# State-space phase of a macaron block: from a loop over eight sequences to one straight stream of 64 units

## The diff under test

The loop over sequences is gone on all engines; all 64 units are issued as one straight stream of 2048 steps. The next sequence's input norm (`head`) runs in unit 5 of a sequence, and its first unit is prepared in unit 7; the final norms and merges run in unit 7 and in unit 0 of the next sequence. The normed input is kept in a tile of its own (`res_in`), and the merges are added straight onto x. `update` no longer waits for its own completion. In a step of VectorE's, update, convolution taps, `soft_lost` and `step_input` now stand between `state_input` and `scan`; gate and the norm's statistics stay behind the scan. Some helper steps move by one, and the unused path with GpSimd making inputs is deleted.

```diff
-        T_TURN = T_NORM + 3
+        T_TURN = T_NORM + 2
+        T_FIN = T_Z - 1
...
+        HEAD_UNIT = 5
+        def other_norm(n):
+            i, at = divmod(n, UNITS)
+            if at == UNITS - 1:
+                return ("final", i, 0)
+            if at == 0 and i > 0:
+                return ("final", i - 1, 1)
+            if at == HEAD_UNIT and i + 1 < B:
+                return ("head", i + 1, 0)
+            return None
...
 def update(n, g):
-    nc.vector.tensor_tensor(half, half, work("out", n, g)..., ALU.add).then_inc(updated, 1)
-    dve.wait_ge(updated, i * UPDATES + 2 * n + g + 1)
-    dve.sem_inc(read_mark(i, "out", n, g)[0], 1)
+    if at < 2 and i > 0 and g == 0:
+        dve.wait_ge(hn_ready, norm_place["final", i - 1, at] + 1)
+    nc.vector.tensor_tensor(res[:, n % 2, tiles, :], residual("unit", n, 0)[:, tiles, :],
+                            work("out", n, g)..., ALU.add).then_inc(read_of("out", n, g), 1)
...
 # VectorE, the order in a step
-with dve.Fori(0, B) as i:
-    normalise(link, tiles, res[:, 0, :, :])
-    link(nc.vector.tensor_copy(res[:, 1, :, :], res[:, 0, :, :]))
...
 for q in range(STEPS):
     state_input(q)
-    if t == T_NORM:
-        norm_moments(n + 1)
-    scan(q)
-    if t % STATE == SUM_LAG and q >= STATE:
-        gate(q // STATE - 1)
-    if n >= 1 and t in (T_UPDATE, T_UPDATE + 1):
-        update(n - 1, t - T_UPDATE)
-    if t == T_UPDATE + 1:
-        norm_stats(n + 1)
-    if n + 1 < UNITS:
-        if T_CONV <= t < T_CONV + HALVES * TAPS:
-            convolve(n + 1, *divmod(t - T_CONV, TAPS))
-    (soft_lost at +3, step_input at +7)
-gate(SUBS - 1)
-for g in range(2):
-    update(UNITS - 1, g)
-norm_stats(UNITS + 1)
-norm_moments(UNITS + 1)
-(merge of the sequence)
+    if more and t == T_NORM:
+        norm_moments(("unit", n + 1, 0))
+    if n >= 1 and t in (T_UPDATE, T_UPDATE + 1):
+        update(n - 1, t - T_UPDATE)
+    if more and T_CONV <= t < T_CONV + HALVES * TAPS:
+        convolve(n + 1, *divmod(t - T_CONV, TAPS))
+    if other is not None and t == T_FIN + 1:
+        norm_moments(other)
+    if other is not None and other[0] == "final" and t in (T_FIN + 7, T_FIN + 8):
+        merged(other[1:], t - T_FIN - 7)
+    for m, h, k in soft_steps(n, t):
+        if k == 4:
+            soft_lost(m, h)
+        if k == 8:
+            step_input(m, h)
+    scan(q)
+    if t % STATE == SUM_LAG and q >= STATE:
+        gate(q // STATE - 1)
+    if more and t == T_UPDATE + 1:
+        norm_stats(("unit", n + 1, 0))
+    if other is not None and t == T_FIN:
+        norm_stats(other)
...
 # ScalarE
-behind = {T_SILU + 1: 1, T_SILU + 2: 1, 2 * STATE - 3: 1, 2 * STATE - 2: 2, 2 * STATE - 1: 1}
+behind = {T_SILU + 1: 1, T_SILU + 2: 1, PER_UNIT - 3: 1}
-                            if t == at + 4:
+                    if k == 5:
                         soft_log(m, h)
```

More of the change, by code:

```diff
@@ L1036, in pieces_at @@
                     found.append(("x", n + 1, t - T_XPROJ))
+            other = other_norm(n)
+            if other is not None and other[0] == "final":
+                if t == T_FIN + 3:
+                    found += [("final", other[1:], g) for g in range(2)]
+                if t == T_FIN + 4:
+                    found += [("merge", other[1:], g) for g in range(2)]
             return found
         start_pieces = [(kind, 0, k) for kind, count in (("turn", 2), ("u", 4), ("z", 4), ("x", 2), ("dt", 2)) for k in range(count)]
-        order = start_pieces + [p for n in range(UNITS) for t in range(2 * STATE) for p in pieces_at(n, t)]
@@ L1069, in mamba_weights_sync, with residual @@
+        def residual(kind, n, d):
+            if kind == "head":
+                return x[:, n * TILES:(n + 1) * TILES, :]
+            if kind == "final":
+                return res[:, d, :, :]
+            return res_in[:, :, :] if n % UNITS < 2 else res[:, n % 2, :, :]
         def mamba_weights_sync(sp):
@@ L1094, in mamba_sync @@
         def mamba_sync(sp):
[L1095 to L1148, removed]
@@ new lines, in store_rows, with load_b @@
+            def store_rows(n):
+                for g in range(2):
+                    sp.wait_ge(*read_mark("x", n, g))
+                sp.dma_start(bc_rows[n % 2], proj[BC:XP, :]).then_inc(rows_stored, 16)
+            def load_b(q):
+                n, t = divmod(q, PER_UNIT)
+                s = t % STATE
+                if t == 0:
+                    sp.wait_ge(rows_stored, 16 * (n + 1))
+                last = q - B_BUFS
+                if last >= 0:
+                    sp.wait_ge(b_copied, last + 1)
+                sp.dma_start(b_all[:, q % B_BUFS, :], bc_rows[n % 2, s:s + 1, :].to_broadcast([P, T])).then_inc(b_loaded[q % B_BUFS], 16)
@@ new lines, in load_c @@
+            def load_c(q):
+                n, t = divmod(q, PER_UNIT)
+                row = STATE + t % STATE
+                if q >= C_BUFS:
+                    sp.wait_ge(multiplied, q - C_BUFS + 1)
+                sp.dma_start(c_all[:, q % C_BUFS, :], bc_rows[n % 2, row:row + 1, :].to_broadcast([P, T])).then_inc(c_loaded[q % C_BUFS], 16)
+            sp.wait_ge(m_begun, 1)
+            load(0)
+            load(1)
+            store_rows(0)
+            load_b(0)
+            for q in range(STEPS):
+                n, t = divmod(q, PER_UNIT)
+                if n + 1 < ALL_UNITS and t == T_XPROJ + 4:
+                    store_rows(n + 1)
+                if q + 1 < STEPS:
+                    load_b(q + 1)
+                load_c(q)
+                if n >= 1 and n + 1 < ALL_UNITS and t == T_UPDATE + 4:
+                    sp.wait_ge(work_ready, place["out", n - 1, 1] + 1)
+                    load(n + 1)
@@ new lines, in piece, with turn @@
+            def piece(*name):
+                if place[name] > 1:
+                    pe.wait_ge(read_of(*name), place[name] // 2)
+            def turn(kind, n, g, norm):
+                if g == 0:
+                    pe.wait_ge(hn_ready, norm_place[norm] + 1)
+                piece(kind, n, g)
+                for j in range(4):
+                    last = nc.tensor.transpose(work(kind, n, g)[:, j * P:(j + 1) * P], xn[:, 4 * g + j, :], ident[:, :])
+                last.then_inc(work_ready, 1)
@@ new lines, in in_proj, with x_proj @@
+            def in_proj(n, kind, k):
+                h, g = divmod(k, 2)
+                pe.wait_ge(m_weights[n % 2], LOADS * (n // 2 + 1))
+                piece(kind, n, k)
+                at = DIN * (kind == "z") + h * P
+                nc.tensor.matmul(work(kind, n, k), w_in[:, n % 2, at:at + P], hnT[:, cols[g]], start=True, stop=True).then_inc(work_ready, 1)
+            def x_proj(n, g):
+                pe.wait_ge(u_ready, 2 * n + 2)
+                piece("x", n, g)
+                for h in range(HALVES):
+                    last = nc.tensor.matmul(work("x", n, g)[0:XP, :], w_xp[:, n % 2, h, :], u[:, 2 * (n % 2) + h, cols[g]], start=(h == 0), stop=(h == 1))
+                last.then_inc(work_ready, 1)
@@ new lines, in dt_proj, with out_proj @@
+            def dt_proj(n, k):
+                h, g = divmod(k, 2)
+                piece("dt", n, k)
+                nc.tensor.matmul(work("dt", n, k), w_dt[:, n % 2, h * P:(h + 1) * P], proj[0:RANK, cols[g]], start=True,
+                                 stop=True).then_inc(work_ready, 1)
+            def out_proj(n, g):
+                pe.wait_ge(gated, 2 * n + 2)
+                piece("out", n, g)
+                for j in range(4):
+                    t = 4 * g + j
+                    for h in range(HALVES):
+                        last = nc.tensor.matmul(work("out", n, g)[:, j * C:(j + 1) * C], sz[:, (2 * n + h) % 4, t * P:(t + 1) * P],
+                                                w_out[:, n % 2, h, :], start=(h == 0), stop=(h == 1))
+                last.then_inc(work_ready, 1)
@@ new lines, in merge @@
+            def merge(who, g):
+                piece("merge", who, g)
+                d = who[1]
+                for j in range(4):
+                    at = slice((4 * g + j) * P, (4 * g + j + 1) * P)
+                    into = work("merge", who, g)[:, j * C:(j + 1) * C]
+                    last = nc.tensor.matmul(into, hnT[:, at], merge_w[:, d, :], start=True, stop=(d == 1))
+                    if d == 0:
+                        last = nc.tensor.matmul(into, m_ones[:, :], merge_b[:, :], start=False, stop=True)
+                last.then_inc(work_ready, 1)
@@ new lines, in make @@
+            def make(kind, n, k):
+                if kind == "merge":
+                    merge(n, k)
+                if kind == "turn":
+                    turn(kind, n, k, ("unit", n, 0))
+                if kind == "final":
+                    turn(kind, n, k, ("final", n[0], n[1]))
+                if kind in ("u", "z"):
+                    in_proj(n, kind, k)
+                if kind == "x":
+                    x_proj(n, k)
+                if kind == "dt":
+                    dt_proj(n, k)
```

(155 more changed lines are left out.)

631 lines of the change are left out of this document (200 added, 431 removed).

## The program it belongs to

```python
def _mamba(x, inW, cw, cb, xpW, dtW, dtb, Alog, Dp, outW):
    u, z = jnp.split(x @ inW.T, 2, axis=-1)               # 256 channels each
    u = jax.nn.silu(causal_conv4(u, cw) + cb)
    dtr, Bm, Cm = jnp.split(u @ xpW.T, [R, R + S], axis=-1)  # S = 16 states
    dt = jax.nn.softplus(dtr @ dtW.T + dtb)
    A = -jnp.exp(Alog)
    # over positions t, for each channel and each of the 16 states:
    #   h = exp(dt_t * A) * h + dt_t * u_t * B_t;   y_t = sum over states of h * C_t
    ...
    return ((y + u * Dp) * jax.nn.silu(z)) @ outW.T

def _stack(x, ...):                                       # 4 layers
    hidden, residual = (x, None)
    for i in range(4):
        residual = hidden + residual if residual is not None else hidden
        hidden = _mamba(_ln(residual, nw[i], nb[i]), ...)
    return hidden, residual

fh, fr = _stack(x, ...)                                   # forward
bh, br = _stack(jnp.flip(x, axis=1), ...)                 # backward
merged = jnp.concatenate([_ln(fh + fr), jnp.flip(_ln(bh + br), axis=1)], axis=-1)
x = x_before + merged @ merge_W.T + merge_b               # x = _layernorm(x_before)
```

## Baseline

| what | value |
|---|---|
| median of 3 runs | 13038.64 us (13038.32 to 13040.72) |
| the profiled execution: own time / span | 13039.82 / 13038.0 us |
| VectorE busy, whole span | 10124.8 us, 78% |
| ScalarE / GpSimd / TensorE busy | 58% / 46% / 69% |
| `scan` (L1616) | 2048 times, mean 2285 ns |
| `state_input` (L1598) | 2048 times, mean 1214 ns |
| `multiply` (L1459, GpSimd) | 2048 times, mean 2565 ns |
| convolution taps with two inputs (L1572) | 384 times, mean 1441 ns |
| from 4200 to 4500 us, inside a sequence: VectorE / ScalarE / GpSimd / TensorE busy | 285.8 / 212.0 / 205.8 / 206.1 us of 300 |
| from 3780 to 3905 us, across the end of a sequence: the same | 66.7 / 61.5 / 38.4 / 57.6 us of 125 |
| one norm's statistics on VectorE (L1546 and L1554) | 1.65 + 0.64 us |
| one half of the merge's addition on VectorE | 0.69 us |

### One profiled run, no edit

The page is one execution under the profiler, slowest core; times in us unless marked ns, Lnnn a source line. Parts: engine busy times, 40 slices in busy tenths (PEclk is TensorE's granted clock), DMA queues, the critical chain, the costliest instruction groups (busy, mean ns, idle before and its releaser), DMA issues.

```text
span 13038.0 us, 112660 instructions
## 1 busy us (share of the span) xinstructions
PE 9056.4 (69%) x27707; PEld 4462.9 (34%) x27707; DVE 10124.8 (78%) x11257; ACT 7557.0 (58%) x9079; POOL 5966.5 (46%) x2639
## 2 busy tenths in 40 slices
PE   4434599967756775676666677667756766776999
PEld 3323477722222222222222222222222222223776
DVE  7767822279979997998999799889979997996222
ACT  1222233367757776775777577667767766775433
POOL 0000000046656665665666566656656665664000
PEclk7666699988888888888888888888888888888999
DMA  1000000057757776775777577767757775774000
GB/s 31 0 0 0 0 0 0 0 183 250 252 195 247 253 248 199 248 253 197 250 246 255 195 250 244 233 220 251 244 202 250 252 252 192 250 254 165 0 0 13
DMA packets 679552, 2208.61 MB, mean 169 GB/s; under 512 B 105081, under 2 KB 140090, under 8 KB 679018
## 3 DMA queue, kind: packets, MB, share of 16 engines
q1 hardware_dynamic: 679018, 2203.03, 50.3%
HBM read 2190.16 MB, written 12.58 MB: 169 GB/s over the span
## 4 chain that ended last, share of the span: by engine, by line
issue 49%; DVE 20%; PE 20%; ACT 7%; POOL 3%; DVEq 1%; ACTq 0%; DMA 0%; POOLq 0%; SPq 0%
DVE psum L1598 11%; PE psum L1240 6%; PE psum L840 4%; PE psum L830 4%; DVE arena L1572 3%; PE psum L1238 2%; ACT arena L1357 2%; DVE arena L1616 2%; ACT psum L1369 2%; PE psum L1186 1%; DVE arena L1530 1%; DVE arena L1587 1%; POOL arena L1459 1%; PE psum L1201 1%; DVE arena L1581 1%
## 5 line engine op out<-in xcount | busy, mean ns | idle before, releaser
L1459 POOL TENSOR_TENSOR arena<-arena 128x1024 f32<-128x1024 f32 x2048 | 5250.0, 2565 | 2770.3 <-DVE arena L1616 2378.1
L1240 PE MATMUL psum<-arena,ident 128*128 128x512 f32 x8192 | 4647.4, 691 | 1775.2 <-POOL arena L1459 1774.4
L1616 DVE TENSOR_TENSOR_SCAN arena<-arena,psum 128x1024 f32<-128x1024 f32 x2048 | 4680.5, 2285 | 261.8
L1369 ACT ACTIVATE psum<-arena 128x1024 f32<-128x1024 f32 x2048 | 2094.7, 1023 | 2043.2 <-DVE arena L1616 2038.4
L1240 PEld LDWEIGHTS psum<-arena,ident 128*128 128x128 f32 x8192 | 1582.7, 211 | 4457.9 <-POOL arena L1459 2907.5
L1598 DVE TENSOR_TENSOR psum<-arena,psum 128x1024 f32<-128x1024 f32 x2048 | 2486.2, 1214 | 180.6 <-ACT psum L1369 155.2
L1357 ACT ACTIVATE arena<-arena,m_col 128x1024 f32<-128x1024 f32 x2048 | 2322.4, 1138 | 17.3 <-POOL arena L1494 15.2
L1476 POOL TENSOR_TENSOR arena<-arena,minus_one 128x8 f32<-128x8 f32 x80 | 16.3, 204 | 2916.6 <-DVE arena L1554 2916.6
L884 ACT ACTIVATE arena<-psum,b 128x512 f32<-128x512 f32 x1024 | 700.5, 687 | 1110.7 <-PE psum L830 1108.3
L792 DVE SCALAR_TENSOR_TENSOR arena<-psum,route,arena 128x128 f32<-128x128 f32 x1024 | 286.7, 344 | 1153.6 <-PE psum L840 1146.0
L1238 PE MATMUL psum<-arena 128*128 128x512 f32 x512 | 403.7, 882 | 934.0 <-DVE arena L1530 905.0
(11 more groups left out here) (193 smaller groups left out, 8381.5 us busy)
## 6 DMA issues: line engine op xcount, KB each, us to landing
arena<-bc_rows SPq DMA_DIRECT2D x4096, 512.0 KB, 4.9
arena<-in_L_attn_fw_in_W_dram SPq DMA_DIRECT2D x32, 256.0 KB
arena<-in_L_attn_bw_in_W_dram SPq DMA_DIRECT2D x32, 256.0 KB
bc_rows<-arena SPq DMA_DIRECT2D x64, 128.0 KB, 2.0
x<-in_L_attn_x_dram SPq DMA_DIRECT2D x8, 512.0 KB, 7.3
arena<-in_L_ffn_w_dram SPq DMA_DIRECT2D x2, 2048.0 KB, 9.7
arena<-in_L_attn_fw_out_W_dram SPq DMA_DIRECT2D x32, 128.0 KB
arena<-in_L_attn_bw_out_W_dram SPq DMA_DIRECT2D x32, 128.0 KB
```

The lines of the kernel that those rows point to most:

```text
L1240: last = nc.tensor.matmul(y_bank[:, cols[g]], ident[:, :], prod[:, q % BUFS, cols[g]], start=False, stop=(s == STATE - 1))
L1369: act.activation(slot_bank[q % 2], b_all[:, q % B_BUFS, :], ACT.Copy).then_inc(b_copied, 1)
L1459: pool.tensor_tensor(prod[:, q % BUFS, :], state[:, q % BUFS, :], c_all[:, q % C_BUFS, :], ALU.mult).then_inc(multiplied, 1)
L1616: nc.vector.tensor_tensor_scan(state[:, q % BUFS, along], decay[:, along], driven[:, along], 0.0, ALU.mult, ALU.add).then_inc(scanned, 1)
```

## Measured

The kernel now needs 6.8% more time.

The changed kernel takes 13926.08 us (median of 4 runs, 13916.6 to 13927.52) against 13039.27 us before: ratio 1.0678, 95% interval 1.0665 to 1.0691, slower by 887 us. The forecast had the right sign, +81 us, and was far too small; the time lies outside the range 12,940 to 13,230 us.

What follows compares the result with a forecast made beforehand. The prediction took VectorE to bound the state-space phase, 95% busy inside a sequence. 13038.6 - 410 (pause) + 500 (moved operations), less some 10 us at the start and end, gave about 13,120 us, range 12,940 to 13,230.

Steps and rivals of the forecast that it cites:

- The pause between sequences is worth about 410 us: Ends of sequences: 206 us between units becomes 137 us, less about 10 us of norms and merges, 7 times: about 410 us saved.
- Operations moved between state_input and the scan find GpSimd's product running and wait for its end: VectorE's step: behind the gate GpSimd's product starts first; nearly every moved operation comes second, about +1.0 us each.
- +8 us per unit: Twelve moved helper operations per unit, after waits that fall away: 63 x 8 = about +500 us.
- The single-input taps "lose somewhat less": Convolution taps with a single input, moved ahead of the scan: lose somewhat less than about 1.0 us each.
- Step_input "loses somewhat less": Step_input, moved ahead of the scan: loses somewhat less than about 1.0 us, as it finds GpSimd backlogged before the change too.
- 1.5 to 2 us given back by waits that fall away: Per unit, in the state-space phase: waits that fall away take 1.5 to 2 us off the moved operations' cost.
- The strongest way to the other side: Moved operations keep 1.26 us, unhindered by GpSimd's product; 410 us stay and 165 us of latency is hidden: 12,465 us.

## Afterwards

### Why the prediction was wrong in size and right in sign

The main cause of the 887 us is VectorE's new order within a step: the operations that moved between `state_input` (which writes the scan's input into PSUM) and the scan. With the old order alone put back, the straight stream took 12967 us instead of 13926, 959 us less. In the looped kernel, with only the taps, `soft_lost` and `step_input` moved and update left behind the scan, the time was 13831 us instead of 13040, 791 us more. Taken off one after the other, the three parts of the change are: the order +959 us, the moved steps of the preparation +346 us, the straight stream -418 us. They give the 887 us by construction; in another sequence of taking off, the shares could differ. The forecast had -410 us for the stream and +500 us for all the rest, which measured +1305 us.

- **The pause between sequences is worth about 410 us: right.** The forecast took it from the period of a sequence less seven units and some 10 us of norms and merges put into running units. With order and steps as before, the stream alone took 12622 us, 418 us less than the loop. Its units took 137.8 us on average against 136.0, which is 14 us per sequence for these norms and merges, and no other cost of a straight program of 64 units shows.
- **Operations moved between state_input and the scan find GpSimd's product running and wait for its end: right.** A convolution tap with two inputs in SBUF took 1.26 us right behind the scan and 2.45 us in its new place, and its step 5.77 us instead of 4.73 us. With GpSimd's product halved, from 2.35 to 1.27 us, and VectorE's program untouched, the tap took 1.45 us and the kernel 12994 us. State_input, update, gate and scan, each with an operand in PSUM, kept their durations. The Trainium skill, page "SBUF — State Buffer", section "Who interferes with whom", says that VectorE and GpSimd share one pair of SBUF ports, and that "Issue order, not op shape, decides who blocks". By it a VectorE operation with two SBUF inputs contends with a GpSimd operation that reads SBUF, `tensor_scalar` with its single one can contend in a two-port mode, and outside these modes an operation with at most one SBUF input does not. The traces agree: taps with two inputs went from 1.26 to 2.45 us, update with one PSUM operand stayed at 0.68 us. The single-input fp32 taps, which are `tensor_scalar` with SBUF on both sides, went from 0.73 to 1.99 us, as the page allows; no run shows in which mode they ran.
- **"+8 us per unit": the term that failed.** It held about +1 us for each of twelve moved operations, somewhat less for step_input and the single-input taps, and took 1.5 to 2 us off for waits that fall away. Measured, a unit went from 136.0 to 158.3 us. Without the 1.7 us of norms and merges that is +20.6 us, 63 times 1300 us. For the taps with two inputs +1 us was right, and `soft_lost` cost less, +0.7 us. The rest of the term was wrong in the four places that follow.
- **The single-input taps "lose somewhat less": wrong.** They lost 1.26 us each, 0.73 to 1.99 us, more than the taps with two inputs.
- **Step_input "loses somewhat less": wrong.** Its duration rose from 1.84 us (all helpers behind the scan) to 3.34 us, and 1.2 us of waiting came in front of it, 128 times: 191 + 153 us. Put ahead of the scan, it has to wait for GpSimd's softplus sum; when that is done, GpSimd takes up its next product 0.09 us sooner than VectorE starts, and step_input waits for that as well.
- **"1.5 to 2 us given back by waits that fall away": wrong in sign.** The shorter gap before the scan did give back 112 us in all, 1.7 us per unit. But a wait that stands ahead of the scan is a wait of the scan. The forecast's twelve operations leave out the two updates of a unit, which moved too and were priced at nothing. Update waited 278 us in all for the output projection, against 137 us with all helpers behind the scan; with update alone moved ahead of the scan, the kernel took 110 us more. With step_input's 153 us, the waits grew by more than they gave back.
- **The moved steps were not priced at all.** The preparation runs one step earlier in a unit, and the later softplus steps one step later. Left out of the sum, they cost 346 us. With the projections alone one step later again, VectorE's waits for ScalarE's PSUM slots fell from 427 to 127 us and the time by 242 us: one step behind the gate, TensorE is still working off its sums, ScalarE's copy of the x projection waits for it, and the next slot stands behind that copy. The other 103 us belong to the softplus steps or to how far ScalarE runs ahead with its decays at a unit's end. Update's wait falls with them from 101 to 9 us; which of the two does it stays open.

The strongest way to the other side, that the moved operations keep their 1.26 us and the time falls to 12,465 us, did not come about. The looped kernel's old order and old steps were the better ones: with them the straight stream is 3.2% faster than the loop (ratio 0.9679, 0.9663 to 0.9695).

### What to carry to other kernels

Where GpSimd reads in each step what VectorE has just written, as here, place VectorE's operations on SBUF tensors right behind the operation that releases GpSimd, and those with a PSUM operand later: who started first was decided here by about 1 us. An operation moved ahead of the one that sets the pace brings its waits along, so price its producer in the trace, and not its duration alone. A shift by one step is not harmless by itself: look in the trace at the queues that it crosses at that step, above all those of an engine that has just been let go.

### What the runs showed of the hardware

Being held up by GpSimd shows as a longer duration, not as idle time: for the changed kernel's 2.53 us tap the trace names no releaser. After a wait for one of GpSimd's results, VectorE did not get ahead of GpSimd either: of 3.36 us of step_input, about 2.1 us went to the GpSimd product that had started 0.09 us earlier (1.23 us is step_input's shortest duration in that kernel). Halving GpSimd's product, on an engine that was busy for 40% of the span, took 932 us off the kernel.
